# A fused tower and token kernel: the timetable that places the token work in the tower's slots gets three rules

## The chip, the cores and the metric

The kernel runs on one core of one Trainium2 chip, as one program. The metric is device time in microseconds (us), from one run's start to its end. Times below are the median of several runs of the same program, or, where the text says so, the one execution that the profiler recorded.

## What is computed

64 images of 64 x 64 pixels go through a tower of four spectral layers (per layer: a 2-D Fourier transform cut to 24 x 12 modes, a complex 32 x 32 channel mix for each mode, the inverse transform, a 1 x 1 convolution added, layer norm, GELU) and three pointwise layers that leave one number a pixel. Each image is then 64 tokens of width 64, which go through a small causal attention, a layer norm, a product-key memory with 8 heads, and a final layer norm. Cut to what matters:

```python
for i in range(4):
    x1 = spectral_conv(h, w1[i], w2[i])           # rfft2, mix of 24 x 12 modes, irfft2
    h = layer_norm(x1 + conv(h)); h = gelu(h)     # no gelu after the last
h = fc3(gelu(fc2(gelu(fc1(h)))))                  # one number a pixel
h = layernorm(h + attn(h))
scores, idx = top_k(sim, 16)                      # for each of 2 key halves, 8 heads
final_scores, pk_idx = top_k(score_pairs, 16)     # softmax over the 16
k, v = sum(scores * keys_table[ind]), sum(scores * values_table[ind])
h = layernorm(h + causal_attention(q, k, v) @ Wo)
```

## The kernel before

**Tower.** `tower(g, slots)` runs once for each of 8 groups of 8 images (an iteration of the outer loop below; g from 0 to 7). It has four layers, L0 to L3, and a last stage, L4. A layer is 25 step slots (`STEP_SLOTS`; a step is 512 pixels: `y_step` on TensorE, square and copy on ScalarE at L494 and L497, sum at L623 and scaling at L654 on VectorE, transposes, a Fourier step) and then 13 mode slots (`MODE_SLOTS`): f3 (2), mix (6), ts (1), hi (2), t3 (2). In a mix chunk TensorE does 48 small products (L425, two passes each in the trace), ScalarE and VectorE each evacuate one bank in four pieces (L572, L716). L4 is 26 slots with `fc1_step`, `fc2_step`, `fc3_step`, most of it GELU on ScalarE. An iteration has 178 slots, numbered 0 to 177 below; the tower uses seven of the eight PSUM banks.

**Token work.** `Ffn` does everything after the tower, a group behind it: while the tower works on group g, the tokens of group g-1 pass, in four tiles of 128 tokens. It has one PSUM bank, so its TensorE work is a line of jobs (`JOBS`, 20 a tile): each job fills the bank, ScalarE or VectorE reads it (semaphore `s_read`), and TensorE may not fill it again before. At the end of each slot every engine does its share of the events that the table puts there, in the table's order.

The events of a tile: `hT, qkv, att, ctx, res1` (attention), `ln1` (a chain of small VectorE operations), `h1T, qpk, sim0, sim1` (scores of the two key halves), then the selection, on VectorE alone: `A...` and `B...` (maximum, find, drop, maximum, find; eight instructions each, L1238, L1240, L1242), `best` and `index` (sums of pairs, L1294), `C...` (as A, over 50 cells), `sub`, `pick...`. The exponentials are `expw` (selection's weights) and `expa` (attention), the rest of the tile `norm`, `kT`, `s0`, `s1`, `pT0`, `o0`, `pT1`, `o1`, `oT`, `res2`, `ln2`. When the last pick is done, GpSimd issues the gathers of the table rows (L1083, 16 a head, 8 heads a tile) into two buffers; `scale` (ScalarE, L1193, four events a head), `fold` and `sum` (VectorE, L1337 to L1347) reduce a head and free its buffer.

**Timetable.** The order is computed in Python before the program is built. `EVENTS` gives each event a time in units of a tile's period. `timetable()` turns it into a slot: `fold`, `scale` and `sum` by the slots' lengths (`TIME`), everything else by an estimate of the room in each slot (`ROOM`), where a mix slot counts 3.5 and a step slot 0.2 to 2.0. Events of one tile stay in order. Nothing limits how many land in one slot. After group 7 the token work of its four tiles runs alone (the tail). In the first iteration there is no token work, in the second there is no tile in its last phase yet.

Of the kernel before, what the change touches and what calls it, by code (L numbers as in the profile page):

```python
# [23 lines left out]
WIDTH, LAYERS, M1, M2N = 32, 4, 12, 12  # L24
NKX, NKY = 2 * M1, M2N
GROUPS = 8
# [30 lines left out]
MODE_SLOTS = {"f3": (2, 5), "mix": (1, 3, 5, 7, 9, 11), "ts": (5,), "hi": (2, 5), "t3": (3, 7)}  # L57
STEP_SLOTS = STEPS + LAG_W
LAST_SLOTS = STEPS + LAG_T2 + 3
# [824 lines left out]
def tile_events(tile):  # L884


    start, end = 0.04, 0.88
    events = [(start - 0.03, "hin")]
    events += [(start + (end - start) * n / len(PRE), kind) for n, kind in enumerate(PRE)]
    events += [(0.65, "expw"), (0.69, "norm")]  # L890
    for u in range(HEADS):
        for p in range(PARTS):
            events.append((0.97 + (u + (p + 1) / PARTS) / HEADS, "scale%d%d" % (u, p)))
        events += [(0.99 + (u + 1) / HEADS, "fold%d" % u), (1.0 + (u + 1) / HEADS, "sum%d" % u)]
    events += [(at, kind) for kind, at in POST]
    return [((tile + TILES) * UNIT + round(at * UNIT), kind, tile) for at, kind in events]
# [15 lines left out]
TIME = slot_ends(3.5, 2.5, 3.5, {"f3": 3.0, "mix": 4.0, "ts": 5.0, "hi": 4.0, "t3": 4.0}, (3.0, 5.6, 3.5))  # L912
ROOM = slot_ends(1.0, 2.0, 0.2, {"f3": 0.7, "mix": 3.5, "ts": 0.5, "hi": 0.7, "t3": 0.7}, (1.0, 1.5, 2.0))
SLOTS = len(TIME)


def timetable():


    table, ready = [], {}  # L920
    for at, kind, tile in EVENTS:
        sums = kind[0:4] in ("fold", "scal") or kind[0:3] == "sum"
        g, part = divmod(at, TILES * UNIT)
        ends = TIME if sums else ROOM
        s = min(g, GROUPS) * SLOTS + (next(n for n, end in enumerate(ends) if part < end) if g < GROUPS else 0)
        chain = (tile, "sums" if sums else "post" if kind in AFTER else "pre")
        if kind == "kT":
            s = max(s, ready[tile, "sums"])
        if sums:
            s = max(s, ready[tile, "pre"])  # L930
        s = max(s, ready.get(chain, 0))
        ready[chain] = s
        table.append((s, at, kind, tile))
    return sorted(table, key=lambda e: (e[0], e[1]))


AFTER = [kind for kind, _ in POST]
# [3 lines left out]
def slot_order(g):  # L941


    slots, jobs, count = [[] for _ in range(SLOTS)], 0, 0
    for s, at, kind, tile in TABLE:
# [477 lines left out]
```

How the kernel before makes its waits and increments, by code:

```python
        def layer_norm(g, st):  # L163
            sp.wait_ge(s_h, g * (STAGES * STEPS) + st * STEPS)
            sp.nop(nofuse=True)
            sp.dma_start(lnc[:, :], d["ln"][bass.ds(st * P, P), 0:2]).then_inc(s_ln, 16)
# [1 line left out]
        def conv_bias(g, st):  # L169
            sp.wait_ge(s_h, g * (STAGES * STEPS) + st * STEPS + 1)
            sp.nop(nofuse=True)
            sp.dma_start(dcc[:, :], d["ln"][bass.ds(st * P, 32), :]).then_inc(s_dcc, 16)
# [5 lines left out]
        def mixed(g, st, n):  # L179
            sp.wait_ge(s_bF, g * B_GROUP + st * B_FWD + B_MIX + n + 1)
            sp.nop(nofuse=True)
# [1 line left out]
        def store_rows(g, n):  # L184
            sp.wait_ge(s_o3, g * PAIRS + n + 1)
            sp.nop(nofuse=True)
            for i in (2 * n, 2 * n + 1):
                q, r = i // 8, i % 8
                for k in range(4):
                    dst = hs[bass.ds(g * 8 + 4 * q + k, 1), 8 * (r // 2) * P:8 * (r // 2 + 1) * P]
                    dst = dst.rearrange("p (j f x) -> p f j x", f=2, x=P)[:, r % 2]
                    row = 64 * (i % 2) + 32 * (k // 2) + k % 2
                    src = o3[row:row + 1, (n % 2) * BANK:(n % 2 + 1) * BANK]
                    sp.dma_start(dst, src.rearrange("p (j x) -> p j x", x=P)).then_inc(s_out[n % 2], 16)
# [1 line left out]
        def tower(g, slots, ahead=True):  # L196
# [22 lines left out]
                if n % 8 == 1 and n > 8 and ahead:  # L219
                    q = n // 8 - 1
                    sp.wait_ge(s_fc1, g * (PAIRS * 8) + 32 * (q + 1))
                    sp.nop(nofuse=True)
```

## Time and profile before

| | |
|---|---|
| median of 3 runs | 6834.09 us (6821.73 to 6841.02) |
| the profiled execution | 6840.01 us, its span 6838.2 us |
| mean granted TensorE clock | 0.768 |
| TensorE matmul busy | 4902.8 us (72%) |
| VectorE busy | 4540.7 us (66%) |
| ScalarE busy | 4004.9 us (59%) |
| GpSimd busy | 4131.8 us (60%) |

The span runs from the first instruction to the last. No engine is busy throughout, and each is the one waited for in some part of an iteration, so the shares alone do not say what an edit is worth: it has to be read by slot. The first iteration is useful for that, since it shows the same tower slots with no token work among them. A slot is taken here to begin when TensorE starts its first tower matmul.

### The profile page before, as it was taken

How to read it: one execution, taken by the hardware profiler on the slowest of the kernel's cores; microseconds unless marked ns; L12 is line 12 of the kernel's file. 1: busy time of each engine (PE TensorE's matmuls, PEld its weight loads, DVE VectorE, ACT ScalarE, POOL GpSimd, SP SyncE). 2: the span in 40 equal slices, each digit the busy share in tenths (PEclk: the TensorE clock that was granted, in tenths of full speed). 3: DMA queues.
4: the chain of work that ended last, by engine and by line, in shares of the span. 5: the costliest groups of instructions: out<-in, count | busy, mean ns of one | idle time of the engine just before them, and what ended most of it. 6: DMA issues, size and time to landing. Idle time of an engine off the chain costs nothing.

```text
span 6838.2 us, 135984 instructions
## 1 busy us (share of the span) xinstructions
PE 4902.8 (72%) x44522; PEld 3841.9 (56%) x44522; DVE 4540.7 (66%) x14790; ACT 4004.9 (59%) x9660; POOL 4131.8 (60%) x4100
## 2 busy tenths in 40 slices
PE   8888877877778787788778877777778777821111
PEld 7865766466646666376655766366655666411111
DVE  5556776677767776678766776678766777644441
ACT  5555665766566665766656665766657665732322
POOL 0000566676656766666766766567666676577775
PEclk9898887887777777878877777978878877855555
DMA  1000121122112221112211221122211222111111
GB/s 40 22 15 18 55 68 51 54 60 60 58 48 61 61 60 56 54 58 60 63 50 51 65 63 57 42 61 71 60 50 54 60 69 60 39 52 52 52 52 42
DMA packets 182079, 362.72 MB, mean 53 GB/s; under 512 B 88000, under 2 KB 90048, under 8 KB 181184
## 3 DMA queue, kind: packets, MB, share of 16 engines
q0 software_dynamic: 131072, 268.70, 13.8%
q1 hardware_dynamic: 50256, 84.79, 3.9%
q8 instruction: 376, 6.16, 0.4%
q14 instruction: 375, 3.07, 0.1%
HBM read 351.10 MB, written 2.10 MB: 52 GB/s over the span
## 4 chain that ended last, share of the span: by engine, by line
PE 39%; DVE 22%; issue 13%; POOL 13%; ACT 10%; SPq 1%; DMA 1%; DVEq 0%; ACTq 0%; POOLq 0%
POOL ffn L1083 13%; PE psum L312 4%; PE psum L437 4%; PE psum L425 3%; PE psum L447 3%; PE psum L296 3%; DVE dk L716 3%; PE psum L283 3%; PE psum L407 3%; PE psum L284 2%; ACT ffn L1193 2%; PE psum L275 2%; PE psum L344 2%; DVE ffn L1240 2%; PE psum L303 2%
## 5 line engine op out<-in xcount | busy, mean ns | idle before, releaser
L1083 POOL DMA_INDIRECT ffn<-in_kv,ffn x4096 | 4131.6, 1009 | 2670.3 <-issue 1947.1
L1193 ACT ACTIVATE ffn<-ffn 128x128 f32<-128x128 f32 x4096 | 1299.5, 393 | 675.3 <-DMA ffn<-in_kv,ffn 672.2
L623 DVE TENSOR_REDUCE ssq<-sq 128x16 f32<-128x512 f32 x640 | 437.2, 683 | 460.1 <-ACT yz L497 428.2
L283 PEld LDWEIGHTS psum<-wconv,h 128*128 128x128 f32 x4096 | 529.9, 200 | 215.2 <-ACT yz L497 117.0
L494 ACT ACTIVATE sq<-psum 128x512 f32<-128x512 f32 x640 | 380.5, 594 | 441.4 <-PE psum L284 281.6
L283 PE MATMUL psum<-wconv,h 128*128 128x128 f32 x4096 | 585.6, 288 | 51.8 <-ACT yz L497 49.6
L1337 DVE TENSOR_TENSOR ffn<-ffn 128x1024 f32<-128x1024 f32 x256 | 313.2, 1224 | 421.0 <-ACT ffn L1193 408.2
L296 PEld LDWEIGHTS psum<-cst,yz 128*128 128x128 f32 x2560 | 315.3, 152 | 475.0 <-issue 246.5
L312 PE MATMUL psum<-cst,pl 128*128 128x96 f32 x4096 | 570.4, 287 | 14.3 <-DVE pl L662 14.3
L296 PE MATMUL psum<-cst,yz 128*128 128x128 f32 x2560 | 442.1, 299 | 181.5 <-DVE yz L654 95.9
L425 PE MATMUL psum<-xg,wm 32*64 32x32 f32 x18432 | 480.2, 273 | 114.2 <-DVE dk L716 61.5
L716 DVE COPY dk<-psum 32x192 f32<-32x192 f32 x768 | 367.0, 478 | 287.2 <-PE psum L425 262.4
L312 PEld LDWEIGHTS psum<-cst,pl 128*128 128x128 f32 x4096 | 541.5, 206 | 19.8 <-issue 12.8
L425 PEld LDWEIGHTS psum<-xg,wm 32*64 32x64 f32 x18432 | 461.6, 200 | 151.7 <-issue 148.6
L284 PE MATMUL psum<-xg,cst 96*128 96x512 f32 x1024 | 539.2, 608 | 0.0
L572 ACT ACTIVATE dk<-psum 32x192 f32<-32x192 f32 x768 | 373.1, 486 | 280.7 <-PE psum L425 253.0
L662 DVE COPY pl<-psum 128x512 f32<-128x512 f32 x512 | 350.0, 686 | 189.3 <-PE psum L312 186.2
L654 DVE TENSOR_TENSOR yz<-yz,rs 128x512 f32<-128x512 f32 x640 | 436.6, 682 | 2.2
L504 ACT ACTIVATE h<-psum,lnc 128x512 f32<-128x512 f32 x512 | 398.4, 778 | 40.0 <-PE psum L296 36.0
L437 PE MATMUL psum<-cst,dk 128*96 128x64 f32 x1536 | 253.7, 368 | 176.2 <-DVE dk L716 139.7
L497 ACT ACTIVATE yz<-psum 128x512 f32<-128x512 f32 x640 | 379.2, 593 | 0.0
L437 PEld LDWEIGHTS psum<-cst,dk 128*96 128x96 f32 x1536 | 248.2, 279 | 182.7 <-issue 173.7
(145 smaller groups left out, 8906.4 us busy)
## 6 DMA issues: line engine op xcount, KB each, us to landing
wm<-in_modes SPq DMA_DIRECT2D x192, 384.0 KB
ffn<-in_kv,ffn POOLq DMA_INDIRECT x4096
tower<-pl SPq DMA_DIRECT2D x512, 2.0 KB
h<-in_x SPq DMA_DIRECT2D x64, 48.0 KB
ffn<-in_consts SPq DMA_DIRECT2D x1, 1497.0 KB, 8.1
ffn<-tower SPq DMA_DIRECT2D x32, 32.0 KB, 1.7
out<-ffn SPq DMA_DIRECT2D x32, 32.0 KB
cst<-in_consts SPq DMA_DIRECT2D x1, 818.0 KB, 4.5
```

What stands on the lines that cost most here:

```text
L283: mm(y[:, j * P:(j + 1) * P], blk, w, start=(j == 0), stop=False, skip_group_check=True)
L284: last = mm(y, fwi[0:96, (r % 2) * P:(r % 2 + 1) * P], gi[0:96, at:at + BANK], start=False, stop=True, skip_group_check=True)
L296: last = nc.tensor.transpose(t_bank[:, j * P:(j + 1) * P], z[:, j * P:(j + 1) * P], ident)
L312: last = mm(a_bank[at % 2][:, j * 96:(j + 1) * 96], p[:, j * P:(j + 1) * P], fw, start=True, stop=True)
L425: last.append(mm(out, wm[rows, w0:w0 + 64], xs[rows, x0:x0 + 32], start=True, stop=True))
L437: last = mm(out[0:96, m * 64:(m + 1) * 64], m2[:, at:at + 96], cbd2, start=True, stop=True)
L504: A(pixel_run(h, i // 8, i), t_bank.rearrange("p (j x) -> p j x", x=P), fn, scale=lnc[:, 0:1], bias=lnc[:, 1:2]).then_inc(s_h, 1)
L623: V.tensor_reduce(ssq[:, b * 64 + (i % 4) * 16:b * 64 + (i % 4 + 1) * 16], sq[:, (i % 2) * BANK:(i % 2 + 1) * BANK].rearrange("p (a c) -> ...
L654: V.tensor_tensor(z, z, r, ALU.mult).then_inc(s_z, 1)
L716: last = V.tensor_copy(mix_dst(m2, n, part), mix_src(src, part))
L1083: self.nc.gpsimd.indirect_dma_start(out=self.gb[:, at:at + 128], out_offset=None, in_=self.d["kv"], in_offset=bass.IndirectOffsetOnAxis(ap ...
L1193: last = A(row, row, ACT.Identity, scale=self.wt[:, n * TOPK + k:n * TOPK + k + 1])
```

## The change

Three rules are added to `timetable()` and two times are altered. A job goes to a slot that no other job has; among the mode slots it must also have no job in the two slots before. An event that is neither a job nor a fold, scale or sum goes to a slot with fewer than three events other than folds, scales and sums. The events ahead of the gathers (of all tiles) and those after them form two lines now, not one for each tile. `expw` moves from 0.65 to 0.69 and `norm` from 0.69 to 0.73 of a tile's period. No event is added or taken away; the tail's order changes only in the places of `expw` and `norm`.

```diff
-    events += [(0.65, "expw"), (0.69, "norm")]
+    events += [(0.69, "expw"), (0.73, "norm")]
...
+JOB_SLOTS = ([True] * STEP_SLOTS + [False] * sum(len(at) for at in MODE_SLOTS.values())) * LAYERS + [True] * LAST_SLOTS
...
-        chain = (tile, "sums" if sums else "post" if kind in AFTER else "pre")
+        chain = (tile, "sums") if sums else "post" if kind in AFTER else "pre"
...
+        if kind in JOBS:
+            while s < GROUPS * SLOTS and (s in taken or not JOB_SLOTS[s % SLOTS] and not taken.isdisjoint((s - 1, s - 2))):
+                s += 1
+            taken.add(s)
+        elif not sums:
+            while s < GROUPS * SLOTS and placed.get(s, 0) >= 3:
+                s += 1
+        placed[s] = placed.get(s, 0) + (not sums)
         ready[chain] = s
+        if chain == "pre":
+            ready["pre", tile] = s
```

What moves in an iteration: in L3's mix slots (141 to 146) ten jobs stood, and two stay (`hT` in 141, `qkv` in 144); the others go to ts, t3 and the first eight slots of L4, and the whole A selection and the start of B with them (slots 156 to 160). In L2's mix slots (103 to 108) six jobs stood (`qpk`, `kT`, `sim0`, `s0`, `sim1`, `s1`); now `res1` and `h1T` stand there, and both score products (`sim0`, `sim1`), `s0`, `s1`, A, B, `best` and `index` go to slots 114 to 119, the first steps of L3. In L0, `o0`, `pT1` and `o1` leave slots 31 to 34 for 33, 36 and 38. The last pick, which starts the gathers, stays in its slot for all four tiles (38, 89, 134, 173), and so does every fold, scale and sum.

TensorE at the start of L3's mix slots, in the loop's body, before. L425 is a tower chunk; L1109 is `hT`, L1111 to L1113 `qkv`, L1115 `att`, L1117 `ctx`, L1119 `res1`, L1121 `h1T`.

```order
L425 MATMUL psum<-xg,wm 64x32 x48
L1109 MATMUL psum<-cst,ffn 64x128
L1111 MATMUL psum<-ffn 64x128
L1112 MATMUL psum<-ffn 64x128
L1113 MATMUL psum<-ffn 128x64
L425 MATMUL psum<-xg,wm 64x32 x48
L1115 MATMUL psum<-ffn 128x128
L1117 MATMUL psum<-ffn 64x128
L1119 MATMUL psum<-ffn 128x64
L425 MATMUL psum<-xg,wm 64x32 x48
L1121 MATMUL psum<-cst,ffn 64x128
```

The same place now (eleven lines are added above, so L1120 is `hT`, L1122 to L1124 `qkv`).

```order
L425 MATMUL psum<-xg,wm 64x32 x48
L1120 MATMUL psum<-cst,ffn 64x128
L425 MATMUL psum<-xg,wm 64x32 x48
L425 MATMUL psum<-xg,wm 64x32 x48
L425 MATMUL psum<-xg,wm 64x32 x48
L1122 MATMUL psum<-ffn 64x128
L1123 MATMUL psum<-ffn 64x128
L1124 MATMUL psum<-ffn 128x64
L425 MATMUL psum<-xg,wm 64x32 x48
L425 MATMUL psum<-xg,wm 64x32 x48
```

Three chunks now stand between `hT` and `qkv`, and nothing of the other eight jobs among the six chunks.

VectorE in the first two step slots of L3, in the loop's body, before: L623 is a tower step's sum, L1337 to L1347 a fold and a sum of a head, L1240 C's first find.

```order
L623 TENSOR_REDUCE ssq<-sq 128x16
L1337 TENSOR_TENSOR ffn<-ffn 128x1024
L1343 TENSOR_TENSOR ffn<-ffn 128x512
L1343 TENSOR_TENSOR ffn<-ffn 128x256
L1347 TENSOR_TENSOR ffn<-ffn 128x2x64
L623 TENSOR_REDUCE ssq<-sq 128x16
L1240 MAX_INDEX ffn<-ffn 128x8 x8
```

The same place now: L1249, L1251 and L1253 are maximum, find and drop, here of A; L1363 and L1366 are `s0`; L1348 to L1358 are the fold and the sum.

```order
L623 TENSOR_REDUCE ssq<-sq 128x16
L1249 MAX ffn<-ffn 128x8 x8
L1251 MAX_INDEX ffn<-ffn 128x8 x8
L1348 TENSOR_TENSOR ffn<-ffn 128x1024
L1354 TENSOR_TENSOR ffn<-ffn 128x512
L1354 TENSOR_TENSOR ffn<-ffn 128x256
L1358 TENSOR_TENSOR ffn<-ffn 128x2x64
L623 TENSOR_REDUCE ssq<-sq 128x16
L1253 MATCH_REPLACE ffn<-ffn 128x64 x8
L1363 TENSOR_TENSOR ffn<-psum,ffn 128x512
L1366 TENSOR_REDUCE ffn<-ffn 128x4
L1249 MAX ffn<-ffn 128x8 x8
```

Between two tower sums that had one selection piece or none there are now two pieces, and then two pieces and a score evacuation; it goes on like this for seven slots.

ScalarE in slots 122 to 126 of the body, before: L1202 is `expa`, L1198 `expw`, L504 the tower's GELU.

```order
L1202 ACT_TABLE_LOAD
L1202 ACTIVATE ffn<-ffn 128x128 x8
L1198 ACTIVATE ffn<-ffn 128x128
L1193 ACTIVATE ffn<-ffn 128x128 x4
L494 ACTIVATE sq<-psum 128x512
L497 ACTIVATE yz<-psum 128x512
L504 ACT_TABLE_LOAD
L504 ACTIVATE h<-psum,lnc 128x4x128
```

Now `expw` (L1209) stands alone in slot 126, after a GELU and before the next.

```order
L1209 ACT_TABLE_LOAD
L1209 ACTIVATE ffn<-ffn 128x128
L494 ACTIVATE sq<-psum 128x512
L497 ACTIVATE yz<-psum 128x512
L504 ACT_TABLE_LOAD
L504 ACTIVATE h<-psum,lnc 128x4x128
```

The same happens in slot 167 (L4). The body has eight table loads before and twelve now.

## Rows read from the trace of the kernel before

**Rows 1.** Busy time by stretch: first iteration, fifth iteration, tail.

```profile
core 0: us, PE busy (x) PEld busy (x) DVE busy (x) ACT busy (x) POOL busy (x), PEclk, DMA share, GB/s
16.00:566.80 550.80, 498.08 (x5185) 394.39 (x5185) 293.50 (x636) 308.82 (x565) 0.00 (x0) 0.90 0.06 19
2876.80:3661.90 785.10, 618.29 (x5564) 484.19 (x5564) 565.83 (x1848) 499.01 (x1208) 519.47 (x513) 0.79 0.20 57
5993.30:6832.60 839.30, 142.46 (x509) 109.37 (x509) 314.26 (x1278) 250.60 (x808) 616.36 (x633) 0.50 0.18 50
```

**Rows 2.** The same view: first iteration, slots 30-38, 103-108, 114-124, 141-146, 152-163.

```profile
94.60:128.00 33.40, 29.17 (x410) 26.65 (x407) 14.08 (x26) 13.74 (x26) 0.00 (x0) 0.64 0.05 13
306.00:323.90 17.90, 14.44 (x576) 13.87 (x577) 11.49 (x24) 12.14 (x26) 0.00 (x0) 0.61 0.24 71
344.70:370.90 26.20, 25.22 (x164) 19.37 (x163) 18.25 (x46) 15.87 (x29) 0.00 (x0) 1.00 0.14 46
414.90:432.60 17.70, 14.04 (x576) 13.62 (x577) 11.46 (x24) 12.03 (x26) 0.00 (x0) 0.62 0.26 70
453.70:502.90 49.20, 41.42 (x227) 20.15 (x225) 24.32 (x55) 28.01 (x50) 0.00 (x0) 1.00 0.00 1
```

**Rows 3.** The same slots in the fifth iteration, and slots 164-167.

```profile
2992.90:3047.90 55.00, 40.24 (x431) 35.55 (x432) 40.06 (x118) 27.82 (x76) 33.18 (x29) 0.53 0.14 42
3284.20:3323.90 39.70, 25.53 (x612) 22.37 (x612) 28.25 (x138) 21.05 (x52) 30.13 (x31) 0.53 0.28 83
3345.00:3384.80 39.80, 29.13 (x164) 21.80 (x163) 31.04 (x120) 31.19 (x81) 30.49 (x31) 0.88 0.27 82
3447.70:3493.00 45.30, 26.68 (x615) 22.96 (x615) 21.59 (x84) 21.37 (x54) 29.22 (x32) 0.53 0.25 73
3515.70:3569.00 53.30, 44.72 (x234) 21.84 (x232) 43.31 (x184) 39.70 (x91) 38.67 (x41) 0.97 0.17 50
3569.00:3609.40 40.40, 30.75 (x142) 12.22 (x140) 20.12 (x65) 30.14 (x70) 21.80 (x23) 0.79 0.15 41
```

**Rows 4.** Order of time, TensorE in L3's mix: start, length, what, idle before.

```profile
3453.37 0.66 PE L1111 MATMUL psum<-ffn 64*64 64x128 f32 x2 [3.76 <-ACT ffn L1175]
...
3469.98 0.40 PE L1121 MATMUL psum<-cst,ffn 128*64 128x128 f32 x1 [5.07 <-issue]
```

**Rows 5.** VectorE's groups by form, 3284.2 to 3361.9: busy, mean ns, idle before.

```profile
L1240 DVE FIND_INDEX8 ffn<-ffn 128x8 uint32<-128x64 f32 x32 | 6.3, 218 | 0.0
L1238 DVE MAX8 ffn<-ffn 128x8 f32<-128x64 f32 x32 | 4.4, 210 | 0.1
...
L1242 DVE MATCH_REPLACE8 ffn<-ffn 128x64 f32<-128x64 f32 x16 | 3.1, 210 | 0.0
...
L1352 DVE TENSOR_TENSOR ffn<-psum,ffn 128x512 f32<-128x512 f32 x2 | 1.4, 692 | 0.2 <-DVE ffn L1242 0.2
L1355 DVE TENSOR_REDUCE ffn<-ffn 128x4 f32<-128x512 f32 x2 | 1.4, 686 | 0.1
```

**Rows 6.** Order of time, VectorE: the fourteen additions of one index.

```profile
3341.20 1.47 DVE L1294 TENSOR_TENSOR ffn<-ffn 128x32 f32<-128x32 f32 x14
```

**Rows 7.** Order of time, VectorE: first and last operation of one ln1.

```profile
3277.26 0.23 DVE L1217 BATCH_NORM_STATS2 ffn<-ffn 128x6 f32<-128x64 f32 x1
...
3279.82 0.54 DVE L1227 TENSOR_SCALAR ffn<-ffn 128x64 f32<-128x64 f32 x1
```

**Rows 8.** Groups by line, fifth iteration: the gathers, and the scale operations.

```profile
L1083 POOL DMA_INDIRECT ffn<-in_kv,ffn x513 | 520.4, 1014 | 265.9 <-issue 153.5 <-DVE ffn L1347 86.9 <-DVE ffn L1324 25.5
L1193 ACT ACTIVATE ffn<-ffn 128x128 f32<-128x128 f32 x512 | 162.3, 394 | 13.8 <-DMA ffn<-in_kv,ffn 13.3
```

**Rows 9.** Order of time, GpSimd: the first gather of a tile's third head.

```profile
3285.65 0.94 POOL L1083 DMA_INDIRECT ffn<-in_kv,ffn  x1 [0.30 <-issue]
```

**Rows 10.** Order of time, ScalarE in slot 122: a GELU, the table load, expa's first.

```profile
3371.61 0.77 ACT L504 ACTIVATE h<-psum,lnc 128x512 f32<-128x512 f32 x1
3372.40 1.28 ACT L1202 ACT_TABLE_LOAD   x1
3373.70 0.40 ACT L1202 ACTIVATE ffn<-ffn 128x128 f32<-128x128 f32 x1
```

More of the change, by code:

```diff
@@ L914 @@
 SLOTS = len(TIME)
+JOB_SLOTS = ([True] * STEP_SLOTS + [False] * sum(len(at) for at in MODE_SLOTS.values())) * LAYERS + [True] * LAST_SLOTS
 def timetable():
-    table, ready = [], {}
+    table, ready, taken, placed = [], {}, set(), {}
     for at, kind, tile in EVENTS:
@@ L929, in timetable @@
         if sums:
-            s = max(s, ready[tile, "pre"])
+            s = max(s, ready["pre", tile])
         s = max(s, ready.get(chain, 0))
+        if kind in JOBS:
[6 more added lines that the diff above has]
+        placed[s] = placed.get(s, 0) + (not sums)
         ready[chain] = s
+        if chain == "pre":
+            ready["pre", tile] = s
         table.append((s, at, kind, tile))
```

## The prediction

> **What bounds the kernel now.** I read busy time by stretch first, once for whole iterations and once slot by slot. An iteration with token work takes 785.1 us, the first one, without it, 550.8 us, and the tail 839.3 us [rows 1]. In the tail GpSimd is busy for 616 us, and the change alters there only two events' places, so I leave it as it is. What the table can win or lose is part of the 234 us by which token work lengthens an iteration; six iterations have all of it, a seventh nearly all.
>
> The reader should then compare the same slots with and without token work. L3's mix slots take 45.3 us against 17.7, L2's 39.7 against 17.9, the stretch from L0's fourth mix chunk to L1's third step (30 to 38) 55.0 against 33.4 [rows 2, 3]. On the other side, L4's slots 152 to 163 take 53.3 against 49.2 and L3's first eleven steps 39.8 against 26.2. So mix slots are where token work costs most. In them the two kinds differ. In L3's mix VectorE is busy for 21.6 of 45.3 us: nobody is full, and the time goes in round trips. In order of time one sees TensorE wait 3.8 us for ScalarE to read `hT` before `qkv`, and 5.1 us before `h1T`, for VectorE's `ln1` [rows 4]. In L2's mix VectorE is busy for 28.3 of 39.7 us, of which 11.5 are the tower's own, and in slots 30 to 38 for 40.1 of 55.0 [rows 2, 3]; there selection pieces are part of what the next chunk waits for. In L3's first steps VectorE has 31.0 us of work in 39.8: nearly full, with a pause of a few us where ScalarE does `expa`.
>
> **What the change does, part by part, per iteration.** (Pieces leave one stretch and enter another, so every part below is a sum of both.)
>
> *Weight of a piece.* Eight maxima take 1.1 us (4.4 over four pieces), eight finds 1.6 (6.3 over four), eight drops 1.55 (3.1 over two) [rows 5]. A selection of five pieces is 2 x 1.1 + 2 x 1.6 + 1.55 = 7.0 us, A and B together 14. `s0` and `s1` are 0.7 + 0.7 us each, 2.8 together [rows 5]; `index` is 1.5 [rows 6], `best`, about half as many additions and two conversions, I estimate at 1.5; `ln1` is 3.1 us from first to last operation [rows 7].
>
> *L3's mix (141 to 151).* Ten jobs become two. The chunks alone need 17.7 us. `hT` and `qkv` keep their TensorE time, some 2 us, as their reads no longer have a follower in the same slot; the fold and sum in 144 delay one evacuation, 1 us. Then the gathers: they don't move, and now the scale of a head asks for its rows sooner. A head's sixteen gathers take 16 x (520.4 + 153.5) / 513 = 21.0 us [rows 8]. The second head of this tile starts some 20 us after the first, and the scale in slot 144, now 20 us sooner than before, would reach it just as it starts. I charge 3 us (0 to 8). So 45.3 becomes 23.7: -21.6 (bounds -14 to -26).
>
> *L2's mix (103 to 113).* 17.9 alone; `res1`, `ln1` (3.1 us on VectorE against a chunk's slack of about one), `h1T`, and the folds add 2.5. The third head's gathers start at 3285.65 [rows 9], the slot that scales it starts at about 3287 and would want all four quarters by 3303, while the last lands about 21 + 2 us after the start, at 3308: 5 us. That makes 25.4 for 39.7: -14.3 (bounds -9 to -19). `qpk` and `kT` in ts and t3 add about as much as the spread-out `hT` to `ctx` ahead of it give back.
>
> *L3's steps (114 to 124).* Here the pieces arrive: A and B 14.0, `s0` and `s1` 2.8, `best` and `index` 3.0, C's first maximum 1.0: 20.8 us more for a VectorE that had 31.0 of 39.8 [rows 3]. `sim0` and `sim1` add two exchanges (TensorE fills, ScalarE reads, VectorE starts), 1.5 us. Against it stands the idle time that VectorE had, 8.8 us; most of it is the pause around `expa`, in which a late VectorE can catch up. If all of it is used the cost is 13.5, if none, 22.3. The pieces come before the pause and the tower's sums and scalings are only two steps ahead of their use, so I take the side of none: +18. Behind each waiting piece on VectorE stand `sum_step` and `z_step`, and ScalarE's square and TensorE's transposes wait for those: TensorE will stand still here.
>
> *L4 (152 to 167).* A (7.0), B's first maximum (1.1), `s0` (1.4), `res1` and `ln1` (3.3) come in, 12.8 us, with 2 us of exchanges. VectorE has 43.3 of 53.3 us before, and is idle for half of the 40.4 us behind that [rows 3]. Slots 152 to 155 have room for `ln1`; 156 to 161 have not, and the rest can be caught up later, two slots' worth. Between 4.8 (all 10.0 us of idle time used) and 14.8 (none): +9.
>
> *Slots 30 to 38.* One pick (a pass over 1,600 elements) and `o0`'s VectorE part leave the mix for ts, whose evacuations leave VectorE free, and `norm` no longer waits there for `expw`. `pT0` still waits for `expa`. Gain between 0 and 9 us, three trips of up to the 3 us or so that [rows 4] show: -5.
>
> *The rest.* `kT` and `sim0` apart from `qpk` in L0 and L1: -3 (bounds 0 and -5).
>
> *Table loads.* `expw` now stands alone between GELUs in slots 126 and 167, so four loads more an iteration, 28 in all. The row gives 1.28 us each, and from the end of the GELU (3372.38) to the first exponential (3373.70) 1.32 us [rows 10]. 4 x 1.28 = 5.1 on ScalarE; in L4 ScalarE is what the slots wait for, in L3 hardly: +4 (0 to 5.1). The Trainium skill says in "ScalarE: Activation LUTs", section "What ACT_TABLE_LOAD costs", that a switch costs a drain of some 1.38 us beside the load of 1.283, 2.66 us in all, and advises to batch calls by table set. By that figure the loads would cost 28 x 2.66 = 74 us, an estimate, instead of 36. The trace agrees with the load and shows no such drain in this place.
>
> *Clock.* In all mix rows the granted clock is 0.53 to 0.64, in L4 1.00 and 0.97 [rows 2, 3], and it falls where TensorE waits: 0.88 in L3's steps with token work against 1.00 without. With VectorE late for 15 us more there, some of the next steps will run at 1.2 instead of 2.4 GHz: +3 (0 to 8).
>
> Sum: -21.6 - 14.3 + 18 + 9 - 5 - 3 + 4 + 3 = -9.9 us. Six full iterations give -59; the second iteration, without the part in slots 30 to 38 and with few of the other job moves, about -3. That is -62 us on the profiled execution's 6840.0: 6778. That execution is 6 us above the median of the runs shown, so I say 6775 us, some 0.9% less.
>
> **The rivals.**
>
> *VectorE's queue takes more than the mix slots give (slower).* Place: slots 114 to 121 and 156 to 163. The pieces cost what they weigh plus the waits of jobs on a late VectorE: +22.3 and +14.8; the gathers hold the mix parts at -9 and -14, tables and clock cost 5.1 and 8, the small parts give 2: the sum is -9 - 14 + 22.3 + 14.8 - 2 + 5.1 + 8 = +25 an iteration at worst, and with the mix parts at my own values, -21.6 and -14.3, still +12. At +12 the iterations give +80 together: 6915. For it: VectorE's 31.0 of 39.8 us. Against it: slots 152 to 163 hold 43.3 - 24.3 = 19.0 us of token work on VectorE now and are only 4.1 us longer for it. It decides from about 13 us above my sum.
>
> The Trainium skill's rule that bears on it, in "TensorE: Matmul & The Clock Gate", section "Why this matters for your kernels", is that pauses between bursts of matmuls bring the half clock back. By that rule, the trace agrees, with 0.88 against 1.00 in L3's steps.
>
> *The gathers hold the pace (no change).* Eight heads take 8 x 21.0 = 168 us, four tiles 672 of 785.1. If the scales wait for rows in both shortened stretches, ScalarE's idle time grows by what the mix gives, and with the pieces' cost nothing is left: 6835. For it: the third head of L2's tile starts only 1.5 us before its slot. Against it: all scale operations wait 13.3 us an iteration now [rows 8], and a tile's 168 us stand against 196.
>
> *The pieces fit (faster by more).* Those 19.0 us for 4.1 in slots 152 to 163 suggest that VectorE hides pieces well. With +13.5 and +5 for the arrivals, no gather waits (-19, -24), -9, -3, +2: -35 an iteration, 6840 - 220 = 6620.
>
> *It does not do what it says* is excluded: the instruction order shows both moves.
>
> **Chances.** Forecast (6700 to 6814) 0.53; pieces fit (under 6700) 0.13; gathers, or sums that cancel (within 0.3%, about what a measurement of this kernel can tell from no change, 6814 to 6855) 0.16; queue (slower) 0.18. So faster 0.66, same 0.16, slower 0.18. The bounds of the parts added one way give -41 and +27 an iteration; they will not all fall alike. The range reaches halfway into both outer rivals, 6690 to 6880.
>
> **What would show it.** L3's mix slots at 22 to 27 us (45.3 before), L2's at 23 to 28 (39.7), with `scale` rows waiting for gathers for more than 13.3 us an iteration. L3's first eleven steps at 54 to 62 us (39.8), VectorE busy for over 85% of them and the clock under 0.88. Slots 152 to 163 at 58 to 68 (53.3). 28 table loads more in the whole run. The tail at 839 us. The prediction is wrong if L3's steps grow by less than 10 us, or if the mix slots keep more than 32 us for a reason other than gathers.

## The result and the profile after

The changed kernel takes 6715.15 us (median, 6705.22 to 6717.86) against 6827.91 us (6820.44 to 6841.02) for the kernel before on the same chip: ratio 0.9825, with a 95% interval of 0.9812 to 0.9837. The two medians lie 113 us or 1.65% apart; the ratio, by which all kernels are compared below, says 1.75% less. The forecast was 0.9%; the time lies in its range, 6700 to 6814. The profiled execution of after took 6705.22 us, its span is 6703.4 us, the mean granted clock 0.782 (0.768 before).

Busy time by stretch, of after; the columns are those of [rows 1]: the first iteration, the fifth, the tail.

```profile
15.90:566.30 550.40, 497.16 (x5184) 393.93 (x5184) 293.38 (x636) 308.47 (x565) 0.00 (x0) 0.90 0.06 19
2819.40:3585.80 766.40, 608.93 (x5564) 476.15 (x5564) 565.90 (x1848) 502.78 (x1212) 516.62 (x512) 0.81 0.22 59
5863.40:6698.00 834.60, 141.62 (x509) 108.57 (x509) 313.63 (x1279) 250.80 (x809) 611.17 (x634) 0.50 0.19 51
```

The first iteration is as long as before [rows 1], the fifth 18.7 us shorter, the tail 4.7 us. VectorE's busy time in the fifth is the same (565.9 and 565.8 us), so the time went out of waits and out of TensorE's clock. The same view by slots, fifth iteration of after: 30 to 38, 103 to 108, 114 to 124, 141 to 146, 152 to 163, 164 to 167. It answers to [rows 3].

```profile
2927.50:2976.10 48.60, 33.55 (x426) 30.68 (x427) 39.31 (x116) 27.94 (x77) 29.02 (x25) 0.61 0.16 42
3217.20:3240.10 22.90, 18.12 (x579) 16.93 (x579) 16.61 (x42) 17.29 (x43) 17.40 (x19) 0.51 0.38 107
3262.90:3319.60 56.70, 38.90 (x189) 28.45 (x187) 49.36 (x274) 32.58 (x83) 34.88 (x38) 0.82 0.23 64
3382.80:3404.20 21.40, 17.05 (x584) 15.92 (x584) 14.12 (x28) 18.81 (x49) 16.38 (x17) 0.55 0.40 111
3427.00:3497.60 70.60, 53.73 (x266) 27.95 (x264) 55.80 (x273) 42.07 (x96) 43.87 (x47) 0.90 0.16 43
3497.60:3534.00 36.40, 27.88 (x144) 10.93 (x142) 19.19 (x62) 30.10 (x69) 19.19 (x20) 0.91 0.15 40
```

The two mix stretches went from 39.7 to 22.9 us and from 45.3 to 21.4. L3's first eleven steps now hold VectorE busy for 49.4 of 56.7 us, L4's slots 152 to 163 for 55.8 of 70.6. One iteration can mislead by a few us, so the table below gives means. It is worked out from the traces: the length of each stretch of slots in the third to the eighth iteration, averaged, in us; the last line is the whole iteration. The columns after the second belong to experiments told below.

```
slots       before     after  exp_back expw_free   late_l3   late_l4     no_l2     find2
  0- 15       59.4      57.8      61.3      60.7      61.0      57.9      57.9      57.9
 16- 29       53.4      50.3      50.6      50.7      50.9      50.8      50.8      54.3
 30- 38       53.5      48.6      49.0      49.0      49.3      48.8      48.6      48.6
 39- 96      219.9     220.1     220.0     221.1     220.1     219.7     220.9     225.6
 97-102       19.6      17.8      17.7      17.8      17.7      17.7      21.4      17.9
103-108       39.8      22.7      22.7      22.8      22.8      22.5      39.8      22.7
109-113       21.2      22.9      22.8      22.6      22.6      22.8      21.3      22.9
114-120       16.9      30.4      30.4      30.3      30.3      30.4      16.8      34.9
121-124       23.1      26.2      33.0      26.2      26.2      32.9      22.7      28.3
125-138       55.9      56.3      55.8      56.1      56.6      55.9      56.4      56.0
139-140        7.4       6.9       8.4       6.9       7.3       8.4       8.9       8.4
141-146       45.3      21.2      21.1      21.2      21.1      21.1      21.2      21.1
147-151       22.5      22.8      23.3      22.8      22.8      23.2      22.5      23.1
152-163       53.1      69.5      71.2      70.9      70.9      71.8      72.9      76.7
164-177       90.7      87.9      88.0      87.5      87.6      88.2      90.0      90.3
  0-177      781.7     761.2     775.3     766.8     767.4     772.0     772.0     788.5
```

An iteration is 20.5 us shorter, where the sum had 9.9. Six of them make 123 us; the second iteration gives 6.6 (736.5 to 729.9) and the tail 4.7. Together that is 134 of the 134.8 us between the two profiled executions (6840.0 and 6705.2). The medians lie 113 us apart, because the profiled run of before was 12 us above its median and that of after 10 us below.

### The profile page after: what moved, and what is told of

It is laid out like the page before. It is cut to its first block, busy times and chain, and to the rows that moved or that the text cites. A ratio compares the mean times of both kernels' runs of the same rounds, so it can differ in the third digit from the quotient of the medians.

```text
span 6703.4 us, 135996 instructions
## 1 busy us (share of the span) xinstructions
PE 4853.9 (72%) x44522; PEld 3797.2 (57%) x44522; DVE 4538.7 (68%) x14790; ACT 4032.3 (60%) x9688; POOL 4097.4 (61%) x4100
## 4 chain that ended last, share of the span: by engine, by line
PE 32%; DVE 27%; issue 14%; POOL 14%; ACT 9%; SPq 1%; DMA 1%; DVEq 1%; ACTq 0%; POOLq 0%
POOL ffn L1094 14%; PE psum L437 4%; PE psum L447 3%; DVE ffn L1251 3%; PE psum L312 3%; PE psum L407 3%; DVE dk L716 2%; PE psum L283 2%; ACT ffn L1204 2%; PE psum L296 2%; DVE pl L662 2%; PE psum L275 2%; DVE ffn L1249 2%; PE psum L284 2%; PE psum L425 2%
## 5 line engine op out<-in xcount | busy, mean ns | idle before, releaser
L623 DVE TENSOR_REDUCE ssq<-sq 128x16 f32<-128x512 f32 x640 | 437.1, 683 | 439.2 <-ACT yz L497 411.9
L283 PEld LDWEIGHTS psum<-wconv,h 128*128 128x128 f32 x4096 | 551.5, 207 | 153.2 <-issue 88.7
L283 PE MATMUL psum<-wconv,h 128*128 128x128 f32 x4096 | 606.4, 295 | 29.3 <-ACT yz L497 28.1
L1348 DVE TENSOR_TENSOR ffn<-ffn 128x1024 f32<-128x1024 f32 x256 | 313.0, 1223 | 420.6 <-ACT ffn L1204 406.5
L425 PE MATMUL psum<-xg,wm 32*64 32x32 f32 x18432 | 485.5, 273 | 135.4 <-DVE dk L716 62.8
L312 PE MATMUL psum<-cst,pl 128*128 128x96 f32 x4096 | 560.5, 284 | 14.3 <-DVE pl L662 14.3
L425 PEld LDWEIGHTS psum<-xg,wm 32*64 32x64 f32 x18432 | 466.6, 200 | 161.5 <-issue 158.5
L504 ACT ACTIVATE h<-psum,lnc 128x512 f32<-128x512 f32 x512 | 398.2, 778 | 43.5 <-PE psum L296 40.4
L1186 ACT ACTIVATE ffn<-psum 128x512 f32<-128x512 f32 (+1 forms) x352 | 167.3, 475 | 335.8 <-DVE ffn L1282 147.6
```

The lines of the kernel that those rows point to most:

```text
L283: mm(y[:, j * P:(j + 1) * P], blk, w, start=(j == 0), stop=False, skip_group_check=True)
L312: last = mm(a_bank[at % 2][:, j * 96:(j + 1) * 96], p[:, j * P:(j + 1) * P], fw, start=True, stop=True)
L425: last.append(mm(out, wm[rows, w0:w0 + 64], xs[rows, x0:x0 + 32], start=True, stop=True))
L623: V.tensor_reduce(ssq[:, b * 64 + (i % 4) * 16:b * 64 + (i % 4 + 1) * 16], sq[:, (i % 2) * BANK:(i % 2 + 1) * BANK].rearrange("p (a c) -> ...
```

## The experiments

All ratios are to runs of the kernel before on the same chip, with their 95% intervals. Edits are against the changed kernel unless said otherwise. The median of the kernel before was 6828 to 6836 us in these comparisons, so a difference of a few us between medians of two experiments says little.

### The two altered times

**exp_back: expw and norm at their old places.**

```diff
-    events += [(0.69, "expw"), (0.73, "norm")]
+    events += [(0.65, "expw"), (0.69, "norm")]
```

> The changed kernel with expw and norm back at 0.65 and 0.69 of a tile's period, so that in L3 and L4 expw shares expa's table loads again: four loads of 1.28 us fewer an iteration, 28 in all; all other rules as in the change. If the loads lie on the path, as the term of the prediction's sum has it (+4 us an iteration), the time is 24 to 36 us under the changed kernel's 6715: 6679 to 6691. If other engines' waits hide them, as the traces of before and after suggest (slots 125 to 138 grew by 0.4 us), it stays within 10 us of 6715.

Measured: 6792.59 us, ratio 0.9946 (0.9928 to 0.9963). Both expectations were wrong, in direction too. The three rules alone are worth 37 us; moving `expw` and `norm` on top of them is worth 77 us, twice as much. What the move removes stands in the waits of one line. First ScalarE at `expw` in the kernel before, then in exp_back, then in after: the instructions of the line, what ended ScalarE's idle time in front of them (us, times), and who waited for them.

```profile
L1198 ACT ACTIVATE ffn<-ffn x32: 292/294/310, 678.2 to 6589.4; 128x128 f32<-128x128 f32 x32
...
  DVE ffn L1303: 25.5, 7
who waited for it (us, times):
  DVE ffn L1328: 10.9, 4
```

```profile
L1209 ACT ACTIVATE ffn<-ffn x32: 292/294/310, 679.0 to 6543.8; 128x128 f32<-128x128 f32 x32
...
  DVE ffn L1314: 73.0, 14
who waited for it (us, times):
  DVE ffn L1339: 11.3, 4
```

```profile
L1209 ACT ACTIVATE ffn<-ffn x32: 292/308/312, 678.5 to 6463.2; 128x128 f32<-128x128 f32 x32
...
  DVE ffn L1314: 5.1, 1
```

L1314 (L1303 before) is `sub`. The rules push A, B and C of L2's tile into L3's first steps, VectorE comes late to `sub`, and `expw` at its old place (slot 122) stands in ScalarE's queue in front of the tower's square, copy and GELU. In exp_back, in order of time, ScalarE in slots 122 to 124:

```profile
3344.89 1.28 ACT L1213 ACT_TABLE_LOAD   x1
...
3355.97 0.31 ACT L1209 ACTIVATE ffn<-ffn 128x128 f32<-128x128 f32 x1 [6.60 <-DVE ffn L1314]
3356.19 1.26 ACT L1204 ACTIVATE ffn<-ffn 128x128 f32<-128x128 f32 x4
3357.36 0.57 ACT L494 ACTIVATE sq<-psum 128x512 f32<-128x512 f32 x1
...
3358.43 1.28 ACT L504 ACT_TABLE_LOAD   x1
3359.73 0.78 ACT L504 ACTIVATE h<-psum,lnc 128x512 f32<-128x512 f32 x1
```

TensorE in the same run, held by that GELU:

```profile
3360.65 1.09 PE L296 MATMUL psum<-cst,yz 128*128 128x128 f32 x4 [5.06 <-ACT h L504]
```

And the same place in after: ScalarE goes from the eight exponentials of `expa` straight to the scale and the tower.

```profile
3306.05 0.78 ACT L504 ACTIVATE h<-psum,lnc 128x512 f32<-128x512 f32 x1 [0.17 <-PE psum L296]
3306.84 1.28 ACT L1213 ACT_TABLE_LOAD   x1
3308.14 0.40 ACT L1213 ACTIVATE ffn<-ffn 128x128 f32<-128x128 f32 x1
...
3311.23 1.26 ACT L1204 ACTIVATE ffn<-ffn 128x128 f32<-128x128 f32 x4
...
3313.47 1.28 ACT L504 ACT_TABLE_LOAD   x1
3314.77 0.78 ACT L504 ACTIVATE h<-psum,lnc 128x512 f32<-128x512 f32 x1
```

The wait of 6.6 us is what the table shows: slots 121 to 124 take 33.0 us in exp_back and 26.2 in after.

**expw_free: the old place, without the wait.** `expw` reads a constant tile and writes a spare one. The selection's weights are thus left without their exponential; ScalarE's work is the same.

```diff
-    events += [(0.69, "expw"), (0.73, "norm")]
+    events += [(0.65, "expw"), (0.69, "norm")]
...
-            act.wait_ge(self.s_sub, t + 1)
-            w = self.wt[:, j * 128:(j + 1) * 128]
-            A(w, w, ACT.Exp).then_inc(self.s_exp, 1)
+            A(self.spare, self.cst[:, 0:128], ACT.Exp).then_inc(self.s_exp, 1)
```

> The changed kernel with expw and norm back at 0.65 and 0.69, but expw takes its 128 numbers from a constant tile and puts them into a spare one, so it waits for nothing; the same engine does the same work in the same slot, in the same table group as expa, and the selection's weights stay without their exponential. With the real expw in this place ScalarE idles 73.0 us for VectorE's sub in 14 waits, and the kernel takes 6793 us. Theory A (this wait, in a queue in order, is what the early place costs): slots 121 to 124 fall from 33.0 to about 26 us an iteration, total 6700 to 6735. Theory B (the place of expw and norm among the jobs, not the wait): 6780 to 6800.

Measured: 6743.46 us, ratio 0.9869 (0.9848 to 0.9889), some 0.8% better than exp_back and still 0.4% behind after. Slots 121 to 124 fall to 26.2 us, as in after. The total missed the forecast of theory A by 8 us, and theory B by far more. So the wait explains the larger part, 8.5 of the 14.1 us an iteration between exp_back and after. Of the rest 2.9 us lie in slots 0 to 15, where `expw` and `norm` don't stand at all. In slots 10 to 12 of the fifth iteration the trace of after has this, by stretch:

```profile
2856.20:2865.50 9.30, 9.30 (x75) 8.57 (x74) 7.00 (x15) 7.95 (x20) 7.47 (x7) 1.00 0.19 49
```

and that of expw_free this:

```profile
2862.30:2879.60 17.30, 17.30 (x75) 15.97 (x74) 10.19 (x25) 8.78 (x20) 10.04 (x10) 0.50 0.15 38
```

Both have 75 matmuls, TensorE busy without a gap, and a granted clock of 1.00 (2.4 GHz) in one and 0.50 (1.2 GHz) in the other: 9.3 us and 17.3. This is expw_free's longest; in three more of its six iterations they take 14.4 to 14.6 us. The clock is at 0.50 through slots 0 to 8 in both and comes back in slot 9 in one and after slot 12 in the other.

**late_l3, late_l4, late_l34, late_not_l1: the late places for some tiles.** Four tiles pass in an iteration; their `expw` stood in slots 30 (L0), 71 (L1), 122 (L3) and 165 (L4).

```diff
-    events += [(0.69, "expw"), (0.73, "norm")]
+    late = 0.04 * (tile % TILES in (2,))
+    events += [(0.65 + late, "expw"), (0.69 + late, "norm")]
```

The tuple is (2,) for late_l3, (3,) for late_l4, (2, 3) for late_l34 and (0, 2, 3) for late_not_l1.

> The changed kernel with the late places of expw and norm for one tile in four alone, the one whose selection ends in L3's steps (slots 122 to 128). Theory A (of the 14 us an iteration the wait for sub in slot 122 is 7, and the rest hangs on the tile that ends in L4): slots 121 to 124 at 26, slots 9 to 15 still at 30, total 6735 to 6755. Theory B (all of it hangs on this tile, the clock too): 6705 to 6725.

> The late places for the tile alone whose selection ends in L4 (slots 165 to 169). Theory A (L4's tile sets when the clock comes back in the next iteration's L0): slots 121 to 124 stay at 33, slots 9 to 15 fall from 30 to 26 us, total 6755 to 6775. Theory B (nothing hangs on it): 6785 to 6800.

> The late places for both of these tiles, the old ones for the tiles that end in L0 and L1. 14 table loads fewer than in the changed kernel. Theory A (the gain is that of these two tiles): 6705 to 6725. Theory B (L0's tile matters too, where norm, pick and pT0 share mix slots): 6735 to 6760.

> The late places for all tiles but the one that ends in L1 (slots 71 to 78), where nothing waited for sub; 7 table loads fewer than in the changed kernel. Theory A: as the changed kernel or a few us less, 6705 to 6718. Theory B (norm in L1's tile holds something behind it when early, or the clock comes back otherwise): 6725 or more.

Measured: late_l3 6738.71 us (0.9858, 0.9843 to 0.9873); late_l4 6782.59 us (0.9929, 0.9915 to 0.9942); late_l34 6725.0 us (0.9835, 0.9822 to 0.9848); late_not_l1 6730.24 us (0.9843, 0.9829 to 0.9857).

late_l3 and late_l34 fell where theory A had them, late_l34 at its very edge; late_l4 came out 8 us above its range and 10 us below exp_back, with intervals that overlap, and late_not_l1 at 6730, in theory B's range, though its interval overlaps that of late_l34. L3's tile alone brings slots 121 to 124 to 26.2 us and gives 8 us an iteration; L4's tile alone leaves them at 32.9 and brings slots 0 to 15 from 61.3 to 57.9. Slots 9 to 15 by iteration (third to seventh) are 30.8, 30.5, 30.5, 30.5, 32.2 us in exp_back and 28.1, 25.9, 26.0, 26.0, 25.9 in late_l4. Nothing waits for `sub` in slot 165 in either: this part of the gain is the clock's return, and with the rules in L4 it goes with two events placed ten slots before the iteration's end. In the fourth to the seventh iteration the four kernels with those rules and the old place (exp_back, expw_free, late_l3, and only_l3 below) take 30.5 or 32.2 us in these slots every time. The nine with the late place and `expa` where it was (among them after, late_l4 and the altered kernels below) take about 26 us, but for one iteration of late_l34 at 28.2. Without the rules in L4 the place does not decide it alone: before has 32.2, 30.3, 30.4, 26.1 us, only_l2 26.1, 30.3, 26.1, 26.1, both with the old place. Both tiles together come within 10 us of after. The tiles in L0 and L1 give nothing that can be told, although L0's had the 25.5 us of waits of the kernel before (late_l34 still has 25.7, late_not_l1 5.1): a wait of 3.6 us (25.5 over seven) in slot 30, in front of the chunk's evacuation, costs nothing that can be told, one of 6.6 us in slot 122 its whole length. My expectation was wrong in that these two kernels have fewer table loads; both have 87 like after, since in L0 and L1 no GELU stands between `expa` and `expw`.

**exp_only: the late places on the kernel before, without the rules.**

> The kernel before with the two times altered (expw at 0.69, norm at 0.73) and none of the three rules. Theory A (ScalarE's queue waits at expw for VectorE's sub): before, ScalarE idles 25.5 us in 7 waits there, and VectorE 10.9 us in 4 waits at norm; both vanish, the 28 table loads cost about 10 us, so about 6805 us (6795 to 6815, ratio 0.996). Theory B (the later place gains by itself what it gained on top of the rules, 78 us): 6755. Theory C (the term of the forecast's sum: only the loads count): 6845 to 6870.

Measured: 6838.34 us, ratio 1.0014 (1.0001 to 1.0028). No gain; all three forecasts missed. Without the rules VectorE is in time for `sub` in slot 122 (ScalarE doesn't wait there), so there is no wait of 6.6 us to remove. Slots 0 to 15 take 57.7 us in the mean, against 59.4 before, with the clock back early in the fourth to the seventh iteration; slots 16 to 29 take 1.5 us more and eat that up. So the altered times are worth nothing alone and 77 us with the rules; the two belong together.

**expw_plain: the same places, no table switch.** `expw` is an Identity here, so the weights lack their exponential.

```diff
-            A(w, w, ACT.Exp).then_inc(self.s_exp, 1)
+            A(w, w, ACT.Identity).then_inc(self.s_exp, 1)
```

> The changed kernel, with expw's exponential replaced by a copy of the same tile (this leaves out the softmax's exponential of the selection weights). Nothing moves; the table loads around expw between GELUs go, some 32 of them. Loads on the path: 6715 - 32 x 1.28 = 6674. Loads hidden: within 10 us of 6715. If it differs from the run with expw moved back, the place of expw and norm matters and not the loads.

Measured: 6701.59 us, ratio 0.9812 (0.9793 to 0.9832), 4 us outside the nearer forecast, that of hidden loads. It has 55 table loads against 87. The medians lie 14 us apart, the ratios 9 us, and their intervals overlap, so 32 loads of 1.28 us, 41 us of ScalarE, cost some 14 us, a third of their length.

**exp_pair: expa late too, beside expw.**

```diff
-("expa", 2.65), ("pT0", 2.69)
+("expa", 2.69), ("pT0", 2.70)
```

> The changed kernel with expa moved to the slot of expw in three of four tiles (126, 167, 75), so that they share a table load again, and pT0 behind it. 24 loads or so fewer. Theory A (loads are nearly hidden; leaving out 32 was worth 14 us): 6700 to 6715, less what pT0 waits for expa now. Theory B (pT0, then o0 and the jobs behind them, wait for the late expa, as ScalarE did for sub): 6725 to 6760.

Measured: 6790.01 us, ratio 0.9937 (0.9918 to 0.9956), worse than after by 75 us and than theory B by 30. It has 59 loads, so saving loads this way costs far more than they do. TensorE stands still in front of `pT0` in slot 126 until the eight exponentials are done, and the tower behind it. The profile names no releaser for that wait ("issue"), but `expa`'s last operation on ScalarE ends 0.1 us before `pT0` starts. ScalarE's last of `expa`, then TensorE's `pT0`:

```profile
3360.53 0.19 ACT L1213 ACTIVATION_READ_ACCUMULATOR ffn<-ffn 128x1 f32 x1
...
3360.82 1.09 PE L1158 MATMUL psum<-cst,ffn 128*128 128x128 f32 x4 [4.96 <-issue]
```

Slot 126 takes 9.5 us there, 4.0 in after (means), slot 76 7.3 against 1.8. In L4 the late `expa` helps: slot 166 takes 6.8 us against 14.5, slot 168 13.6 against 9.5, so 3.6 us an iteration are won there. No run moves it for L4's tile alone.

### The three rules by region, with the old places of expw and norm

**only_l2, only_l3, only_l01.** The condition stands ahead of both loops; 97 and 139 for only_l2, 139 and 178 for only_l3 (L4 included), 0 and 97 for only_l01. All have the old times, as exp_back.

```diff
-            while s < GROUPS * SLOTS and placed.get(s, 0) >= 3:
+            while s < GROUPS * SLOTS and 97 <= s % SLOTS < 139 and placed.get(s, 0) >= 3:
```

> The kernel before with the new rules in slots 97 to 138 alone (L2's end, L3's steps): L2's mix is thinned and A, B, best and index go to L3's first steps. Theory of the prediction, with the traces' sizes: -18 to -20 us in the mix and ahead of it, +17 in L3's steps, so 6828 within 15 us. Rival, that every thinned mix pays by itself: 6.6 iterations of about -10 us, 6760.

> The kernel before with the new rules in slots 139 to 177 alone (L3's modes, L4): ten jobs become two in L3's mix, A moves to L4. Theory: -24 us in the mix, +14 to +16 in L4, so about -9 us an iteration and 6765 to 6775. Rival: L4's slots would have been late anyway from the pieces that L2's change sends through L3, and alone it gives more, -15 us an iteration, 6730.

> The rules in slots 0 to 96 alone (L0 and L1), expw and norm at their old places: the last of the three parts. The three rules with the old places gave 0.9946, L2's part alone 1.0065 and L3's with L4's alone 0.9930. If the parts add, this one gives 0.9951, 6800 us (6790 to 6812). If they don't, because a part changes when the clock comes back in the next: outside of that.

Measured: only_l2 6872.74 us, ratio 1.0065 (1.0046 to 1.0084); only_l3 6785.02 us, 0.9930 (0.9911 to 0.9948); only_l01 6807.74 us, 0.9958 (0.9942 to 0.9974). The deviations add to -0.47%, exp_back has -0.54%: with the old places the regions add, within the noise. only_l01 lies in its forecast; only_l3 is 10 us above its theory's range, and only_l2 30 us above its. The L2 part, for which the sum had a cost of 3.7 us an iteration in its own stretches, is a loss: its mix gives 17.5 us, and slots 109 to 124 take 25 us more, 10 of them in 121 to 124, where ScalarE waits for `sub`. Of the 73.0 us in only_l2's line 47 are new; only_l3 has 25.7, as before.

**no_l2: the rules everywhere but in L2's part, the late places kept.** The condition is `not 97 <= s % SLOTS < 139`.

> The changed kernel without the rules in slots 97 to 138 (L2's mix and L3's steps have their old table, but expw and norm keep the later places). Theory A: the loss that the L2 part showed alone (39 us) was the wait for sub at expw; with expw later, slots 97 to 138 take 176.3 us with the rules and 176.5 without, so the rules are worth nothing there: 6700 to 6725, ratio 0.981 to 0.984. Theory B (moving selection pieces from L2's mix to L3's steps is a loss of its own): 6670 to 6690.

Measured: 6742.98 us, ratio 0.9871 (0.9851 to 0.9891), between the forecasts and outside both. With the late `expw` the L2 part is worth 28 us, but not where it moves work: slots 103 to 138 take 157.0 us here and 158.5 in after. So even without the wait, L2's thinned mix and its arrivals in L3 come out even or a little worse. What is longer here stands in slots 97 to 102 (21.4 against 17.8), 139 to 140 (8.9 against 6.9) and 152 to 163 (72.9 against 69.5), and the mean granted clock is lower in them: 0.85 against 1.00 in 97 to 102, 0.82 against 1.00 in 152 to 157. The profiled execution was the slowest of five, 30 us above the median, so these columns exaggerate. How the L2 part brings a better clock no run shows.

### How pieces weigh on VectorE

**find2: the finds of A and B twice.** The extra indices go to a tile of their own and are not used.

```diff
+                if seg == NK:
+                    V.max_index(sl(self.spare, h).bitcast(U32), sl(vals, h), x)
                 last = V.max_index(sl(idx, h).bitcast(U32), sl(vals, h), x)
```

> The changed kernel with every find of A and B done twice, the extra one into a place of its own: 32 finds a tile more, 6.2 us of VectorE at the measured 0.19 us each, and no other work. Theory A (VectorE is what slots 114 to 124 and 156 to 163 wait for): each of the two stretches grows by 5 to 6.2 us; with 2 to 4 us for each of the other two tiles 15 to 19 us an iteration, some +105 to +135 us: 6820 to 6850. Theory B (VectorE's idle time takes half or more): +3 or less in each stretch, 6755 to 6775.

Measured: 6900.15 us, ratio 1.0102 (1.0083 to 1.0121): 185 us more than after, more than theory A had. By the estimate of 6.2 us a tile, 24.8 us more of VectorE an iteration lengthen an iteration by 27.3. Over the whole execution VectorE is busy for 195 us more; after first, then find2:

```profile
PE 4853.9 (72%) x44522; PEld 3797.2 (57%) x44522; DVE 4538.7 (68%) x14790; ACT 4032.3 (60%) x9688; POOL 4097.4 (61%) x4100
...
PE 4938.6 (72%) x44522; PEld 3858.9 (56%) x44522; DVE 4733.6 (69%) x16838; ACT 4033.9 (58%) x9688; POOL 4089.8 (59%) x4100
```

By stretch, find2 in slots 114 to 124 and 158 to 163:

```profile
3355.60:3419.00 63.40, 41.20 (x188) 30.96 (x187) 56.07 (x339) 32.51 (x83) 36.30 (x39) 0.73 0.20 59
...
3550.20:3605.90 55.70, 40.08 (x177) 18.86 (x177) 48.39 (x292) 28.39 (x62) 24.59 (x27) 0.82 0.12 32
```

VectorE has 6.7 us more in the first than after has, and the stretch is 6.7 us longer. In the means the two stretches grow by 6.6 and 7.2 us (152 to 163), and the tiles in L0 and L1, which I had at 2 to 4 us, by 4 and 5.5. So a stretch in which VectorE is behind grows by about what VectorE gets to do. The granted clock falls too, 0.82 to 0.73 in the first.

**cap2 and no_cap: two pieces in a slot, or any number.**

```diff
-            while s < GROUPS * SLOTS and placed.get(s, 0) >= 3:
+            while s < GROUPS * SLOTS and placed.get(s, 0) >= 2:
```

no_cap has `while False:` there.

> The changed kernel with at most two selection pieces in a slot instead of three. In L3 the same work then fills slots 114 to 124 instead of 114 to 120, in L4 156 to 166. Theory A (what counts is VectorE's whole work while it is behind): no gain in L3, 56.6 us for slots 114 to 124 or up to 1 us an iteration less; total 6705 to 6725. Theory B (each slot can hide a piece or two, and a third is what stalls): slots 114 to 124 fall to 50 us or less, L4 by 3: 6640 to 6680. In both sub stays ahead of expw, so no wait of ScalarE for it.

> The changed kernel without the cap of three pieces; the job rules and the late expw stay. Ten selection pieces then stand in slot 116, five in 114. Theory A (VectorE's whole work counts, not its spread): slots 114 to 124 at 56 to 59 us, total 6705 to 6730. Theory B (many pieces in one slot stall the tower's sums, ScalarE and TensorE, and the clock falls): slots 114 to 124 at 61 us or more, 158 to 163 up by 3, total 6750 to 6790.

Measured: cap2 6772.78 us, ratio 0.9917 (0.9901 to 0.9933); no_cap 6766.71 us, 0.9904 (0.9885 to 0.9922). Both lose half of the gain or so. In no_cap slot 116 holds ten pieces, and slots 114 to 124 take 62.6 us in the fifth iteration, with VectorE busy for 51.2 of them (56.7 and 49.4 in after):

```profile
3285.40:3348.00 62.60, 36.05 (x189) 27.75 (x187) 51.16 (x276) 32.71 (x83) 41.18 (x43) 0.76 0.23 64
```

So the pile itself costs 6 us there, against theory A; the total lies where theory B had it, but slots 158 to 163 fell by 3 us where it had them rise. Slots 30 to 38 take 3.8 us more (52.4). In cap2 slots 114 to 124 do get shorter, from 56.6 to 53.6 in the mean, but slots 125 to 138 grow by 5.7, 71 to 81 by 5.4 and 164 to 167 by 4.2, while everything behind the spread pieces moves back: `sub` stands in slot 124 and not in 122, a pick's first product in 127 and not in 126, `norm` in 129 and not in 128. Slot 128 takes 9.7 us against 4.8. Neither theory had that, and no run shows which of these moves costs it.

Apart from expw_plain, which leaves the exponential out, no kernel was faster than the changed one.

## Why the prediction was right in direction and half as large as the gain

The table compares the terms of the sum with the traces, in us an iteration, first for the rules alone (exp_back against before), then what the two altered times add (after against exp_back).

| term of the sum | forecast | rules alone | altered times |
|---|---|---|---|
| L3's mix, 141 to 146 | -21.6 | -24.2 | +0.1 |
| L2's mix, 103 to 113 | -14.3 | -15.5 | +0.1 |
| L3's steps, 114 to 124 | +18 | +23.4 | -6.8 |
| L4, 152 to 167 | +9 | +16.2 | -2.7 |
| slots 30 to 38 | -5 | -4.5 | -0.4 |
| the rest | -3 | -1.8 | -4.4 |
| table loads | +4 | | in the rows above |
| clock | +3 | in the rows above | in the rows above |
| sum | -9.9 | -6.4 | -14.1 |

**The failed step is the one on table loads.** Apart from a share of the -5 in slots 30 to 38, it priced the move of `expw` and `norm` by the loads alone, at +4 us an iteration; measured, the move is worth -14.1, 18 us on the other side. The loads' number was right (28 more, 59 to 87) and their price some twice too high (+4 is about 26 us in the run, where 32 loads cost some 14). What the step left out was the queue: `expw` waits for `sub`, and behind it stand the tower's square and GELU. The wait is shown by expw_free, which takes it away and wins 8.5 of the 14.1 us. The same prediction makes VectorE late in exactly these slots and never asks which queue waits for its last piece there. The trace of before already had the wait, 25.5 us in seven times at this line, in L0's tile.

The rules alone missed the other way: without the loads the sum had -13.9 us for them, and they gave -6.4. That the time lies in the stated range is thus in part luck, as a loss too small on one side stands against a gain left out on the other.

**L3's steps** came out at +16.6 in after (+18 forecast), but by way of two errors that nearly cancel. The pieces cost more at the old place (23.4), because ScalarE's pause around `expa`, in which VectorE was to catch up, becomes ScalarE waiting for VectorE; and the late `expw` takes 6.8 back. That almost none of VectorE's idle time would cover the pieces was right: it was 8.8 us before and is 7.3 in the row of after, and find2 shows the same by itself. VectorE's added work, however, was 18.3 us there (31.04 to 49.36), not 20.8. Slots 114 to 124, VectorE's busy share (0.87) and the clock (0.82 in the row, 0.88 before) are within what I had named.

**L4** was mis-sized: +13.6 in after, where +9 had half of VectorE's idle time as cover. The upper bound (14.8) was the nearer one: VectorE has 12.5 us more to do in slots 152 to 163 (43.31 to 55.80), these slots take 69.5 us in the mean, above the 58 to 68 I had named, and only some 3 us come back in 164 to 167.

**The mix parts** hold, each a little more than forecast (-24.2, -15.5). The gathers' charge in L3's mix (3 us) was not needed: ScalarE waits for no gather in 141 to 151. In L2's mix and ts to t3 it is some 3 us an iteration (5 charged). For the fifth iteration the scale line of after answers to the second of [rows 8], whose idle time for gathers was 13.3 us:

```profile
  DMA ffn<-in_kv,ffn: 19.5, 9
```

**The clock** was forecast as a cost of 3 us. In L3's steps the share fell as said. Elsewhere it went the other way: in slots 97 to 102 from 0.93 to 1.00 (1.8 us shorter), in slots 9 to 15 from 0.76 to 0.88 (2.1 us shorter; the shares are means of the third to the seventh iteration).

**The rivals.** The queue of VectorE (slower) has its mechanism shown, in only_l2 (+0.65%): there the arrivals and the wait at `expw` do outweigh the mix. Pieces that fit, the fast rival, is excluded by the arrivals (+16.6 and +13.6 where it had +13.5 and +5) and by find2. The gathers don't hold the pace: they end no wait in L3's mix and some 3 us an iteration in L2's.

The page "ScalarE: Activation LUTs" of the Trainium skill, section "What ACT_TABLE_LOAD costs", gives 2.66 us for a switch with its drain. By that, 32 switches would be 85 us, an estimate. The traces agree with the load and show no drain: in after the load starts at 3306.84 as the GELU ends, and the first exponential follows at 3308.14, 1.30 us later. expw_plain, without 32 of them, gained some 14 us. The Trainium skill advises in "ScalarE: Activation LUTs", section "Table sets: the hidden batching unit", to batch calls by table set. Doing so by delaying `expa` does not pay here: exp_pair has 28 loads fewer and is 75 us slower.

**What stays open.** Why the clock comes back in slot 9 rather than after slot 12, when TensorE runs the same instructions in both, I can't tell. No run sets the clock alone. With the rules in L4 it goes with the places of two events in slots 165 to 169, and by which path is not shown. So 5.6 of the 14.1 us are not explained, and located only in part (slots 0 to 15, and 152 to 163). No run moves `norm` without `expw`. no_cap takes away the limit of three pieces alone; none does that with the rule on jobs or with the merged lines, so the 37 us of the three rules are split by region and not by rule.

## What to carry to other kernels

When an event moves, ask first which queue it stands in and what it waits for, and only then what it costs to run. A wait in an in-order queue costs what stands behind it, so here it cost nothing that could be told in front of a mix chunk (3.6 us) and its whole length in front of a GELU (6.6 us). If an edit makes one engine late, list every instruction of the other engines that waits for its last piece in that place. And test two parts of a change together as well as apart: here one was worth 0.5%, the other nothing, and both 1.75%.

## What the runs showed of the hardware

The same slots take one of a few lengths, and the length goes with the mean granted clock. In all 18 profiled executions, six iterations each, slots 9 to 15 take about 26.0 us (clock 0.88 to 0.91), 28.2 (0.80 or 0.81), 30.5 (0.72 or 0.73) or 32.2 (0.64), and nothing between; slots 139 and 140 take 6.9 us (1.00) or about 9.9 (0.67 to 0.69), but for one at 9.0 (0.75). An execution mixes them, and kernels differ in how many iterations are at which. So a difference of 2 to 3 us an iteration in a stretch that no edit touches can be the clock, and should be held against its row.

Gaps of TensorE aren't needed for the half clock to last: in expw_free it stays at 0.50 through slots 10 to 12, with TensorE busy for all of their 17.3 us.

Where VectorE is behind, a microsecond of it cost about a microsecond: 195 us more of VectorE in find2 made the kernel 185 us longer, and 24.8 us (estimated) an iteration lengthened an iteration by 27.3.
